# Four message-passing layers on one core: another order of stages on TensorE and ScalarE in the last layer's first pass

### What is the reference?

```python
msg_s = (s_n @ Ws_src)[src] + (s_n @ Ws_dst)[dst]           # rows of source and target
msg_v = (v_n . Wv_src)[src] + (v_n . Wv_dst)[dst]
y0, y1 = rsh[:, 0], rsh[:, 1:4]
w1 = rbf @ W_rbf                                            # weights of the edge, 224
m1_s, m1_v = _cg_tp(msg_s, msg_v, y0, y1, *split(w1))       # first tensor product
a = leaky(m1_s @ W_alpha) . alpha_dot                       # scores, 4 heads
val_s = m1_s @ Ws_val                                       # value map
val_v = (m1_v . Wv_val) * sigmoid(val_s @ Wg)
m2_s, m2_v = _cg_tp(sigmoid(val_s), val_v, y0, y1, w2...)   # second tensor product
h = concat(m2_s @ Ws_vlin, m2_v . Wv_vlin)                  # linear map, kept for the second pass
# second pass: softmax of a by target, sum of alpha * h by target, output map
```

### What was edited?

Two lists are put in another order, and one lag changes. On TensorE the linear map goes behind the second transposes, and the products with the target rows and for the edge's weights go ahead of the value map. On ScalarE the copies of the weights and `turns` go ahead of `values_out`, and the lag of `linear_out` goes from 1 to 2. No operation, operand or buffer changes.

```diff
@@ ScalarE
-                unrolled(TILES // 2, [(-3, m1_turned), (1, linear_out), (-3, values_out), (0, m2_turned), (-3, by_y0),
-                                      (-10, dst_rows_out), (-6, weights_by_y0_3), (-6, turns)])
+                unrolled(TILES // 2, [(-3, m1_turned), (2, linear_out), (-6, weights_by_y0_3), (-6, turns), (-3, values_out),
+                                      (0, m2_turned), (-3, by_y0), (-10, dst_rows_out)])
@@ TensorE
-                unrolled(TILES // 2, [(-3, turn_m1), (1, linear), (-3, values), (0, turn_m2), (-10, dst_rows), (-6, edge_w3)])
+                unrolled(TILES // 2, [(-3, turn_m1), (-10, dst_rows), (-6, edge_w3), (-3, values), (0, turn_m2), (1, linear)])
```

### Where does the old version spend its time?

The page is one execution under the profiler, slowest core; times in us unless marked ns, Lnnn a source line. Parts: engine busy times, 40 slices in busy tenths (PEclk is TensorE's granted clock), DMA queues, the critical chain, the costliest instruction groups (busy, mean ns, idle before and its releaser), DMA issues. The chain is left out here.

```text
span 7789.5 us, 116607 instructions
## 1 busy us (share of the span) xinstructions
PE 7043.4 (90%) x33974; PEld 4688.6 (60%) x33974; DVE 6588.8 (85%) x18950; ACT 3847.2 (49%) x10190; POOL 4542.4 (58%) x3342
## 2 busy tenths in 40 slices
PE   5999999997799999989999998499999999999488
PEld 3444444444445554554554555388888888888366
DVE  7999999997688777757777777399999999999795
ACT  2444444443323332342323333277777777777385
POOL 1777777774377766626766662566666666665000
PEclk7999999997699998888999998699999999999697
DMA  7999999999222222212222221344444444443263
GB/s 214 167 169 169 165 169 168 167 163 195 65 56 58 57 58 55 57 29 59 60 60 59 60 60 25 77 86 88 85 88 86 88 86 87 86 87 75 77 192 105
DMA packets 546085, 770.71 MB, mean 99 GB/s; under 512 B 91377, under 2 KB 399958, under 8 KB 545206
## 3 DMA queue, kind: packets, MB, share of 16 engines
q0 software_dynamic: 317184, 409.16, 32.4%
q1 hardware_dynamic: 224038, 353.46, 14.7%
q10 hardware_dynamic: 4240, 0.64, 0.1%
HBM read 456.10 MB, written 306.82 MB: 98 GB/s over the span
## 5 line engine op out<-in xcount | busy, mean ns | idle before, releaser
L674 POOL DMA_INDIRECT fore<-node_table,src_i x1664 | 1767.7, 1062 | 920.8 <-issue 485.4
L1557 DVE TENSOR_TENSOR work<-work 128x128 f32<-128x128 f32 (+6 forms) x4942 | 2012.8, 433 | 53.8 <-DMA work<-src_sum 27.5
L748 POOL DMA_INDIRECT fore<-src_table,put_i x784 | 1375.1, 1754 | 802.3 <-ACT fore L1056 610.9
L712 POOL DMA_INDIRECT src_sum<-work,put_i x832 | 1316.4, 1582 | 561.8 <-ACT work L895 397.1
L1313 PE MATMUL bank<-work 128*128 128x384 f32 (+1 forms) x3328 | 1345.9, 553 | 77.1 <-DVE work L1557 69.1
L1313 PEld LDWEIGHTS bank<-work 128*128 128x128 f32 x3328 | 667.3, 211 | 837.0 <-issue 387.1
L907 ACT ACTIVATE work<-bank 64x512 f32<-64x512 f32 x416 | 246.1, 592 | 1783.2 <-PE bank L1280 1186.2
L1557 DVE TENSOR_TENSOR work<-work,bank 128x384 f32 (+6 forms) x2080 | 897.2, 431 | 158.2 <-remote 72.7
L1265 PE MATMUL bank<-work 128*128 128x480 f32 x1664 | 781.3, 604 | 2.9 <-DVE work L1557 2.7
L1294 PE MATMUL bank<-w_fc,work 64*128 64x192 f32 x3328 | 678.2, 345 | 93.5 <-issue 66.1
L1294 PEld LDWEIGHTS bank<-w_fc,work 64*128 64x128 f32 x3328 | 551.8, 194 | 348.3 <-issue 317.1
(11 more groups left out here) (275 smaller groups left out, 13032.5 us busy)
## 6 DMA issues: line engine op xcount, KB each, us to landing
edge_h<-work SPq DMA_DIRECT2D x196, 320.0 KB
work<-edge_h SPq DMA_DIRECT2D x196, 320.0 KB, 3.3
work<-keys SPq DMA_DIRECT2D x196, 256.0 KB
fore<-in_dst_row SPq DMA_DIRECT2D x196, 256.0 KB
fore<-node_table,src_i POOLq DMA_INDIRECT x1664
work<-in_edge_attr SPq DMA_DIRECT2D x196, 128.0 KB
src_sum<-work SPq DMA_DIRECT2D x4, 6240.0 KB, 37.5
work<-src_sum SPq DMA_DIRECT2D x100, 240.0 KB, 4.4
```

The lines of the kernel that those rows point to most:

```text
L674: return pool.indirect_dma_start(dst, None, table, bass.IndirectOffsetOnAxis(ap=idx, axis=0), bounds_check=bound, oob_is_err=True)
L712: pool.indirect_dma_start(src_sum[t], bass.IndirectOffsetOnAxis(ap=put_i[:, e:e + 1], axis=0), E.run[:, g % 2, t * 480:(t + 1) * 480], Non ...
L748: pool.indirect_dma_start(T.rows[:, b, t, :], None, src_table, bass.IndirectOffsetOnAxis(ap=put_i[:, e:e + 1], axis=0), compute_op=ALU.add ...
L1557: return V_.tensor_tensor(o, p, q, op)
```

### How long did it take before?

| what | value |
|---|---|
| time, median of 3 runs | 7803.87 us (7789.52 to 7815.28) |
| profiled execution, own time / span | 7791.42 us / 7789.5 us |
| busy over the span: PE, DVE, ACT, POOL | 90%, 85%, 49%, 58% |
| linear map of the last layer's first pass, first and last start | 5040.8 us and 7214.7 us |
| 6000 to 6500 us: PE, PEld, DVE, ACT, POOL busy | 500.00, 448.68, 484.28, 386.98, 312.79 us |
| granted TensorE clock in that stretch | 1.00 |

### Faster or slower?

Change in run time: +2.1%.

The changed kernel takes 7968.75 us (median of 8 runs, 7940.07 to 7979.93), the kernel before 7799.51 us (8 runs beside them): ratio 1.021, 95% interval 1.0193 to 1.0228, 169 us slower. The forecast was 7920 us, with a range of 7850 to 7985.

The account below looks back on a forecast made before the run. No engine simply full: VectorE, TensorE and ScalarE hand each 11.13 us group round in a ring. VectorE's extra idle time, 0.49 plus 0.1 us, times 196 groups gave 116 us more: 7920 us, range 7850 to 7985.

Parts of the forecast that it names:

- The product comes due about 0.8 us ahead of its operand: On TensorE, the target-row product of an even half would come due near 6004.7, before VectorE's comparison ends at 6005.52.
- VectorE would idle 0.81 us: Per group, a 4.82 us chain after the comparison against 4.01 us on VectorE: 0.81 us idle in place of 0.32.
- register work: Register work ahead of the target-row product, hidden before the change, may add some 0.1 us per group, an estimate.
- the small products: TensorE's products with the target rows and for the edge's weights, put at 1.04 us of the chain (6008.23 to 6009.27).
- handover: Last term of the chain from the comparison's end to VectorE's second part, put at 0.05 us.
- value map 1.45: TensorE's value map as a term of the chain after the comparison: 1.45 us (6006.12 to 6007.57).
- ScalarE's part 2.28: Chain term from the end of the value map, through ScalarE's results, to VectorE's second part: 2.28 us.
- VectorE's work: What VectorE has to do while the chain after the comparison runs: 4.01 us per group (6005.52 to 6009.53).
- the wait mostly reappears ahead of the value map: TensorE's 0.28 us wait ahead of the first transposes should mostly return there, the small products being about as long as those before.
- the sum: Per group, from the comparison's end to VectorE's second part: 1.04 + 1.45 + 2.28 + 0.05 = 4.82 us.
- The gain the other way: If the comparison came in time, VectorE's 0.32 us idle per group would go: 63 us less, 7741 us; chance of faster 0.07.

### Why was the prediction right in its direction and short in its size?

The main cause of the slowdown is the one that was forecast: the target-row product of a group's first half was moved ahead of the moment at which VectorE finishes the one-hot matrices it multiplies with. TensorE, which takes its products in the order of its list, stands 1.06 us in every group in front of that product with the value map behind it, and VectorE then waits 1.17 us, in place of 0.32, for what comes out of the value map. 196 groups x 0.85 us are 167 us; 169 us were measured. With the radial product alone put in front of the waiting product, all else of the change kept, the time is that of the kernel before (ratio 1.0013, 0.9996 to 1.003).

Point by point:

- *The product comes due about 0.8 us ahead of its operand.* Right: it was 0.92 us (TensorE is free at 5999.29, the comparison ends at 6000.21). It begins 0.14 us after the comparison's end. Taking the products one half later ended the wait in every group and brought the ratio from 1.021 to 1.0035.
- *VectorE would idle 0.81 us, plus 0.1 us for register work: 0.59 us more per group, 116 us in all.* Too small; the idle time rose by 0.85 us. The failed term is the small products, put at 1.04 us: from the start of the target-row product to that of the value map the kernel after takes 1.32 us (6000.35 to 6001.67). The missing 0.28 us is a gap behind the radial product, and 196 x 0.28 = 55 us is about all that the forecast fell short. The rest agrees: handover 0.14 us against 0.05 plus the 0.1 allowed for register work (what it consists of no run shows), value map 1.45, ScalarE's part 2.28, VectorE's work 4.02 against 4.01.
- *TensorE waits 0.28 us for a copy of ScalarE ahead of the first transposes; the new order hides that copy, but the wait mostly reappears ahead of the value map.* It does reappear there, and the sum, which runs through that very place, left it out. The reading of it as a wait for a copy failed: it is time that the radial product takes. In the kernel after the same 0.28 us stands ahead of the value map although the copy had ended at 6000.38, 1.29 us before; with the radial product in front of the target-row product it stands ahead of that one. In all three orders it stands behind the radial product, and the gap of 0.17 us ahead of it. With the kernel before and its target-row products one half sooner, where TensorE's granted clock was 0.50 for a part of each group, the two gaps there are 0.54 and 0.33 us, about twice as long: they go with TensorE's own clock and not with another engine. The profile had named ScalarE, whose copy happened to end close by. So there was hardly a wait to be hidden.
- *The gain the other way, 63 us from VectorE's remaining idle time.* It did not come. With the products one half later, the groups in which TensorE did not wait took 11.06 to 11.10 us against 11.13 before, and VectorE still waited 0.23 to 0.27 us for ScalarE in them; what holds that wait there was not told apart.

A point on reading TensorE's load. Before the change its weight loads were busy 448.68 us of 500, and its matmuls all 500. The Trainium skill (Perfetto Trace Analysis, "Identifying the Most-Contended Engine") advises judging TensorE's headroom by MFU (its arithmetic against the peak) and by how busy its weight loads are, matmul busy time being no good measure. By the weight loads TensorE had a tenth to spare here. The trace agrees only in part: 0.45 us of each half of 5.57 us, 8%, are the two gaps beside the radial product, which stayed in every order that was run, so that most of that tenth was not there to be won by another order.

What stays open: what makes the two gaps (the width of the radial matmuls, or its weights of 16 rows beside others of 96 and 128) was not told apart. For the one behind, the matmul rows show the radial matmuls still at work in it (6001.10 to 6001.75, by modelled ends). The remaining 0.35% of the kernel with the products one half later fits the loads of window numbers into registers, one in eight halves, and was not tested.

### What carries over to other kernels?

Before an instruction moves forward on an engine that works in order, list the moment at which each of its operands is ready, by the producer's place in its own list, and not only the copies that the new order is to hide: an operand that came 2.7 us early before the change came 0.9 us late after it. What the waiting costs is the whole chain behind it, less the work the other engine has meanwhile, so a short product put in front of the waiting one, in place of behind it, can give everything back. A gap that a profile puts down to a late releaser is a wait only if it shrinks when the releaser comes earlier; look for the same gap where the releaser ended long before.

### What did the runs show of the hardware?

TensorE's granted clock held at 1.00 from 5500 to 7000 us in the kernel after, though TensorE stood 1.06 us in every group. In the kernel before with its target-row products one half sooner (one run), TensorE stood 2.92 us in each group, and when it went on the clock read 0.50, the 1.2 GHz level, for some 6.6 us of every 17.07 (0.50 from 6008.8 to 6015.4, 1.00 from 6015.6). The same weight loads of the target-row product took 1.04 us there in place of 0.57, and the two gaps beside the radial product 0.33 and 0.54 us in place of 0.17 and 0.28. The stretch at this clock took 2.97 us longer than the forecast of that run had it, which was added up from rows at the full clock; that is half of the 5.94 us by which the group grew.
